# A new order of loads and queues at the head of a four-layer graph kernel, with idle matmuls placed anew

## The chip, the cores and the metric

One Trainium2 chip, all 8 of its cores, two dies of four. Each core runs the same program on its own 16 of the 128 graphs; nothing is exchanged between cores. The metric is the device time of one execution in microseconds (us), which the slowest core sets. A profiled execution shows, for each core, the span from its first to its last instruction; the execution's own time is somewhat longer than the longest span.

## The reference, cut to what matters

Four graph layers, each on a layer norm of x with a relu behind it, each added to x:

```python
h = relu(layernorm(x)); x = x + L0(h, adj)   # learned transition matrix, three hops
h = relu(layernorm(x)); x = x + L1(h, adj)   # graph attention, softmax over one axis, elu
h = relu(layernorm(x)); x = x + L2(h, adj)   # three graph convolutions
h = relu(layernorm(x)); x = x + L3(h, nodemask, adj, adj)   # 8 heads of attention, then W_out
```

x is 128 graphs x 128 nodes x 256 features in fp32, adj 128x128 for each graph, and all weights are fp32 (256x256, the attention's 256x1536 and 512x256). For L0: scores come from `X @ Wv @ aw`, the transition is `A * exp(leaky_relu(scores))` divided by its row sum, and the result is `relu(sum over k of T^k X Wk + bk)`.

## The kernel before, in words

A core works on its 16 graphs in 8 pairs. Every engine has one queue, written out by hand as a list of calls from line 306 (the loads) to the end of `build`: `f_hop2_hi(1)` is the first half of the product "hop 2" for pair 1, and so on. An engine goes through its queue strictly in that order; each call begins with waits on semaphores for its inputs, and the keyword arguments of TensorE's calls are waits for the PSUM bank that it will write (`BANK`, line 149, gives each tile of each pair its bank). So what stands behind a waiting call waits with it.

Weights and activations are split into a high part (fp32r, written by ScalarE, `high_part`, line 508 f.) and a low part (raw minus high, written by VectorE, `low_part`, line 1008 f.), and each product is the sum of three matmuls. A weight is loaded raw by SyncE (`load_weight`, line 266) into an area that a later stage reuses: wq, wk and wv into `area_a`, wout into `area_c`. A split weight is ready when both parts have been written.

The start of pair 1 runs like this. SyncE issues every load on one queue: `load_x` (line 284; from pair 4 on it waits for `x1` of three pairs before), `load_adj` (line 288), `load_masks` (lines 298 and 299: the mask rows broadcast to 128 partitions, and the mask columns, 2 KB moved in elements of one byte). VectorE takes the statistics of x (`f_stats0`, line 958), GpSimd raises them to the power -1/2 (`power`, line 365), VectorE normalises (`f_apply0`, line 971), and TensorE transposes (`f_transpose0`, line 1574) into the bank T_h0, from which ScalarE and VectorE write h0 high and low (lines 528 and 982). `f_hop2_hi`, `f_hop2_lo` multiply h0 by Wk[2], extended by two attention columns. Those columns come from `attention0` (eight matmuls of two columns on `wv_t` and the packed `cols`, both waited for by `att_in`), a constant from `attention_constant` (four such), and the second layer's from `attention1` (eight). `biases` multiplies ones with three rows of biases (`load_bias_rows`, lines 278 to 280).

Then `f_logits0` (line 1670) spreads a column over the rows, ScalarE's `f_exp0` (lines 550 and 554) and VectorE's `f_transition` (lines 1030 to 1039) make the transition matrix, `f_trans_T` (line 1692) transposes it, and `f_agg1`, `f_agg0` apply it on top of `f_hop1` and `f_hop0`, which wait for the splits of k1 and k0. VectorE's `f_hops` and `f_x1` (lines 1047 and 1052) finish layer 0. Layer 1's `f_logits1` (line 1731), `f_exp1` (line 588) and `f_attend1` follow.

TensorE's queue also holds idle matmuls (`keep_clock`): products of a zeroed bf16 tile of 512 columns into a bank of their own, `WARM_UP` (4, line 34) of them at the very start, 8 ahead of `attention0`, 4 ahead of `f_trans_T(1)`:

```python
pe.wait_ge(sem["const_set"], 1)
keep_clock(WARM_UP)
pe.wait_ge(sem["const_set"], 3)
biases()
keep_clock(8)
attention0()
f_transpose0(1)
attention_constant(bias_rows=1)
attention1()
f_hop2_hi(1, att0=1)
```

Of the kernel before, what the change touches and what calls it, by code (L numbers as in the profile page):

```python
# [4 lines left out]
def build(nc, x, adj, adj_t, nodemask, att_cols, l0_wv_t, l0_wk, l0_bk, l1_w, l1_w_t,  # L5
# [28 lines left out]
    WARM_UP = 4  # L34
# [3 lines left out]
    with ctx:  # L38
# [96 lines left out]
        def as_chunks(area, start, width):  # L135
# [14 lines left out]
            "bias": ((0, 1),),  # L150
            "att0": (2,),
            "T_h0": (7, 0, 7, 6, 2, 4, 0, 5),
            "attc": (1,),
# [5 lines left out]
            "TRANS_T": (7, 0, 7, 7, 3, 5, 5, 6),  # L159
# [3 lines left out]
            "H_PRIME": (6, 3, 6, 1, 0, 4, 2, 7),  # L163
            "ZT": (2, 0, 7, 6, 5, 6, 4, 1),
            "Y1": (6, 0, 0, 1, 3, 1, 2, 1),
            "SUP_A": (2, 6, 1, 1, 6, 5, 6, 0),
            "Y2": (4, 2, 6, 3, 7, 0, 6, 6),
            "SUP_B": (6, 4, 3, 3, 2, 5, 3, 2),
            "OUT": (2, 4, 6, 3, 5, 3, 7, 5),
# [16 lines left out]
            "warm": (6,),  # L186
# [74 lines left out]
        def _(sp):  # L261
# [50 lines left out]
            load_w1_t()  # L312
            load_weight("w1")
            load_weight("k0")
            load_x(2)
            load_adj(1)
            load_adj_t(1)
            load_weight("g1")
            load_x(3)
            load_adj(2)  # L320
            load_weight("g2")
            load_weight("wq")
            load_weight("g3")
# [8 lines left out]
            load_masks()  # L332
            load_x(5)
            load_adj(5)
            load_adj(6)
            load_x(6)
            load_adj(7)
            load_adj_t(4)
            load_x(7)
            load_adj(8)  # L340
            load_x(8)
            load_adj_t(5)
            store(1)
            load_adj_t(6)
            load_adj_t(7)
            store(2)
            store(3)
            load_adj_t(8)
# [8 lines left out]
        def _(gp):  # L357
# [13 lines left out]
            def masks(n):  # L371

                for q in range(4):
                    again(gp, f"row_max{q}", n, 2)
                if n == 1:
# [46 lines left out]
            power(1, 2)  # L422
            distance(1)
            power(2, 1)
            x2_bias(1)
            power(1, 3)
            power(0, 5)
            power(0, 6)
            power(1, 4)
            x2_bias(2)  # L430
            power(2, 2)
            masks(1)
            bias(1)
            power(3, 1)
            distance(2)
            power(2, 3)
            power(0, 7)
            x2_bias(3)
            x3_bias(1)
            masks(2)  # L440
            power(2, 4)
            bias(2)
            power(1, 5)
            power(0, 8)
            probs(2, 1)
            masks(3)
            distance(3)
            probs(0, 1)
            x2_bias(4)
            power(1, 6)  # L450
            power(3, 2)
            x3_bias(2)
            bias(3)
            power(3, 3)
            probs(0, 2)
            probs(2, 2)
            power(2, 5)
            x2_bias(5)
            masks(4)
            distance(4)  # L460
            power(1, 7)
            power(2, 6)
            probs(2, 3)
            x3_bias(3)
            bias(4)
            probs(0, 3)
            masks(5)
            power(3, 4)
            distance(5)
            bias(5)  # L470
            x3_bias(4)
            x2_bias(6)
# [3 lines left out]
            power(1, 8)  # L476
            distance(6)
            masks(6)
            power(2, 7)
            x2_bias(7)  # L480
            bias(6)
            x3_bias(5)
            probs(2, 5)
            probs(0, 5)
            power(3, 6)
            x2_bias(8)
            power(2, 8)
            masks(7)
            distance(7)
            bias(7)  # L490
            probs(0, 6)
            probs(2, 6)
            x3_bias(6)
            masks(8)
            distance(8)
            power(3, 7)
            x3_bias(7)
            power(3, 8)
            bias(8)
            probs(0, 7)  # L500
            probs(2, 7)
            probs(0, 8)
            probs(2, 8)
# [3 lines left out]
        def _(act):  # L507
# [179 lines left out]

            high_part("k1", D)
            attention0_hi()
            high_part("k2", D)  # L690
            f_h0(1)
            high_part("w1", D)
            attention1_hi()
            high_part("k0", D)
            f_sup2(1)
            f_row_logit(1)
            f_exp0(1)
            high_part("g1", D)
            f_trans_T(1)
            f_h0(2)  # L700
# [4 lines left out]
            f_exp0(2)  # L705
            f_h0(3)
            high_part("wq", INNER)
            high_part("wk", INNER)
            f_trans_T(2)
            f_h1(1)  # L710
            high_part("g3", D)
            f_agg1(2)
            f_sup2(3)
            f_row_logit(3)
            high_part("wv", INNER)
            f_exp_adj(1)
            f_exp0(3)
            f_logits1(1)
            f_wh(1)
            f_h0(4)  # L720
            f_exp1(1)
            f_trans_T(3)
            f_agg1(3)
            f_neg(1)
            f_elu(1)
            high_part("wout", D)
            f_sup2(4)
            f_h1(2)
# [3 lines left out]
            f_trans_T(4)  # L732
            f_wh(2)
            f_zt(1)
            f_h1(3)
            f_agg1(4)
            f_logits1(2)
            f_h0(5)
            relu_hi(1, 1)
            relu(1, 1)  # L740
            f_sup2(5)
            f_row_logit(5)
            s_sup_a(1)
            f_exp0(5)
            f_exp1(2)
            f_h1(4)
            relu_hi(2, 1)
            relu(2, 1)
            f_neg(2)
            f_elu(2)  # L750
# [200 lines left out]
        def _(dve):  # L951
# [182 lines left out]
            def s_stats3(n):  # L1134
                norm_stats(3, x3, n)
# [1134 lines left out]
```

## Time and profile before

| What | us |
| --- | --- |
| median of 3 runs | 305.43 |
| lowest and highest of them | 305.1 and 305.77 |
| the profiled execution | 306.96 |
| longest span in it (core 1) | 305.0 |
| shortest span in it (core 2) | 301.3 |
| TensorE busy on core 1 | 296.2 |
| VectorE, ScalarE, GpSimd busy on core 1 | 237.9, 193.5, 88.2 |

A page of the profile shows one core's execution; times in it run from that core's first instruction. A busy time counts an engine's own instructions, so a long busy time alone does not say that the engine sets the end; the chain of waits, followed back from the last instruction, does. The timeline lists instructions in order of time, and in brackets how long the engine stood idle before one and what ended that. Matmuls overlap their neighbours, so starts are compared, not lengths added. The row of a load's landing gives the time from its issue to its last byte.

### The profile page before, as it was taken

Reading aid. Unit: us, or ns where it says so; the run is one execution under the profiler, and the core shown is the slowest. Engines: PE = TensorE matmul, PEld = TensorE weight load, DVE = VectorE, ACT = ScalarE, POOL = GpSimd, SP = SyncE. Lnnn points to the kernel's source line nnn. Section 1 sums busy time; section 2 is a strip of 40 time slices with the busy share of each in tenths; the row PEclk is TensorE's granted clock in tenths of the full one; section 3 lists DMA queues with packets and bytes.
Section 4 is the critical chain, followed back from the end, with each engine's and each line's share of the span. In section 5 each row is a group of like instructions: output and inputs, shape, how many; then the busy total and the mean of one; then the engine's idle time right before and its main releaser. Section 6 shows DMA issues by size and latency. Waiting matters only on the chain.

```text
span 305.0 us, 7287 instructions; the slowest of 8 cores (301.3 to 305.0 us)
## 1 busy us (share of the span) xinstructions
PE 296.2 (97%) x2426; PEld 274.2 (90%) x2426; DVE 237.9 (78%) x889; ACT 193.5 (63%) x630; POOL 88.2 (29%) x114
## 2 busy tenths in 40 slices
PE   8898989999999999999999999999999999999995
PEld 3696979898999999999999999999999999999895
DVE  1549999999997797799889745787897878547984
ACT  2235777477885697568368676584685796428671
POOL 1101112214363181023603420244350535122021
PEclk9999999999999999999999999999999999999999
DMA  4970652101120000010001000100010001010002
GB/s 91 273 239 3 184 91 55 52 3 40 31 53 3 2 18 2 0 56 0 19 0 38 1 2 0 46 9 2 3 35 2 2 0 35 2 38 0 2 0 73
DMA packets 14895, 11.49 MB, mean 38 GB/s; under 512 B 2949, under 2 KB 13962, under 8 KB 14858
## 3 DMA queue, kind: packets, MB, share of 16 engines
q1 hardware_dynamic: 14858, 11.03, 13.2%
q8 instruction: 20, 0.33, 0.5%
q14 instruction: 17, 0.14, 0.2%
HBM read 8.93 MB, written 2.10 MB: 36 GB/s over the span
## 4 chain that ended last, share of the span: by engine, by line
PE 87%; DMA 5%; DVE 4%; ACT 1%; issue 1%; SPq 1%; POOL 0%; DVEq 0%; ACTq 0%
PE ps L1560 78%; PE ps L1863 5%; PE ps L1574 3%; DMA area_a<-l_wqkv 2%; DMA x<-x 2%; DVE stats L958 1%; DVE hn L971 1%; PE ps L1731 1%; PE ps L1670 0%; PE ps L1692 0%; ACT ps L550 0%; DVE h_lo L982 0%; POOL rstd L365 0%; ACT wv_hi L509 0%; DVE edge L1030 0%
## 5 line engine op out<-in xcount | busy, mean ns | idle before, releaser
L679 ACT ACTIVATE area_a<-ps,row_max 128x128 f32<-128x128 f32 x128 | 45.6, 393 | 14.7 <-DVE row_max L1158 14.6
L365 POOL TENSOR_TENSOR rstd<-veps,expo 128x2 f32<-128x2 f32 x32 | 24.4, 765 | 81.6 <-DVE veps L966 81.4
L1158 DVE CUSTOM_DVE_ANT_0 ps<-penalty,ps 128x128 f32<-128x128 f32 x128 | 32.7, 324 | 3.9 <-PE ps L1560 3.8
L679 ACT ACTIVATION_READ_ACCUMULATOR area_a<-ps,row_max 128x1 f32 x128 | 29.7, 232 | 0.0
L407 POOL TENSOR_TENSOR area_a<-area_a,inv_exps 128x512 f32<-128x512 f32 x16 | 17.4, 1090 | 40.2 <-DVE inv_exps L1164 39.9
L1560 PE MATMUL ps<-k_lo,h_hi 128*128 128x256 f32 (+1 forms) x96 | 27.9, 300 | 0.0
L1560 PE MATMUL ps<-k_hi,h_hi 128*128 128x256 f32 (+1 forms) x96 | 27.2, 292 | 0.0
L403 POOL TENSOR_TENSOR x_biased<-x,bias_rows 128x512 f32<-128x512 f32 x8 | 10.5, 1318 | 55.8 <-DVE x L1189 55.5
L958 DVE BATCH_NORM_STATS2 stats<-x 128x6 f32<-128x256 f32 x64 | 23.9, 414 | 2.8 <-DMA x<-x 2.6
L1560 PE MATMUL ps<-k_hi,h_lo 128*128 128x256 f32 (+1 forms) x96 | 25.2, 307 | 0.0
L1175 DVE TENSOR_TENSOR area_b<-ps,bias_T 128x512 f32<-128x512 f32 x32 | 21.2, 685 | 3.7 <-PE ps L1863 3.6
L982 DVE SCALAR_TENSOR_TENSOR h_lo<-ps,h_hi 128x512 fp32r<-128x512 f32 x24 | 16.5, 687 | 7.3 <-ACT h_hi L651 5.0
L1560 PEld LDWEIGHTS ps<-k_lo,h_hi 128*128 128x128 f32 x96 | 19.3, 201 | 0.2
L1122 DVE TENSOR_TENSOR y_lo<-y,y_hi 128x256 fp32r<-128x256 f32 x32 | 15.9, 534 | 4.5 <-ACT y L630 4.4
L971 DVE TENSOR_SCALAR hn<-x,mv,rstd 128x256 f32<-128x256 f32 x48 | 18.2, 426 | 1.3 <-POOL rstd L365 0.9
L1560 PEld LDWEIGHTS ps<-k_hi,h_hi 128*128 128x128 f32 x96 | 19.2, 200 | 0.1
L1863 PE MATMUL ps<-ident,area_a 128*128 128x128 f32 x128 | 18.2, 274 | 0.0
L1158 DVE DVE_READ_ACCUMULATOR2_ANT row_max<- 128x1 f32 x128 | 18.1, 141 | 0.0
L1560 PEld LDWEIGHTS ps<-k_hi,h_lo 128*128 128x128 f32 x96 | 17.6, 202 | 0.4 <-DVE zt_lo L1115 0.2
L1560 PE MATMUL ps<-g_lo,y_hi 128*128 128x256 f32 x64 | 16.7, 293 | 0.0
L1560 PE MATMUL ps<-area_c 64*128 64x128 f32 x256 | 16.4, 278 | 0.1
L1560 PE MATMUL ps<-wout_lo,ot_hi 128*128 128x256 f32 x64 | 16.5, 292 | 0.0
(168 smaller groups left out, 945.6 us busy)
## 6 DMA issues: line engine op xcount, KB each, us to landing
x<-x SPq DMA_DIRECT2D x8, 256.0 KB, 5.3
out_x<-x SPq DMA_DIRECT2D x8, 256.0 KB, 2.2
area_a<-l_wqkv SPq DMA_DIRECT2D x3, 512.0 KB, 8.8
adj_ij<-adj SPq DMA_DIRECT2D x8, 128.0 KB, 4.3
adj_ji<-adj_t SPq DMA_DIRECT2D x8, 128.0 KB, 3.0
area_b<-l_wk SPq DMA_DIRECT2D x3, 256.0 KB, 7.5
area_c<-l_w SPq DMA_DIRECT2D x2, 256.0 KB, 7.1
area_c<-l_wout SPq DMA_DIRECT2D x1, 512.0 KB, 7.2
```

What stands on the lines that cost most here:

```text
L365: gp.tensor_tensor(rstd[k][n % 2][:, :], veps[k][n % 2][:, :], expo[:, :], ALU.pow).then_inc(sem[f"rstd{k}"], 1)
L403: gp.tensor_tensor(x3_biased[:, :, :], x3[:, :, :], per_graph(bout_bc), ALU.add).then_inc(sem["x3_biased"], 1)
L407: gp.tensor_tensor(half(exps, q), half(exps, q), half(inv_exps, q).unsqueeze(2).broadcast_to([P, HALF, N]), ALU.mult)\
L679: e = act.activation(half(exps, q)[:, i, :], bank(f"dots{q}", n)[:, i * N:(i + 1) * N], ACT.Exp, bias=half(row_max, q)[:, i:i + 1], scale= ...
L958: b = dve.bn_stats(stats[k][s][:, g, :], src[:, g, :])
L971: dve.tensor_scalar(hn[k][:, g, :], src[:, g, :], mv[k][n % 2][:, g, 0:1], rstd[k][n % 2][:, g:g + 1], ALU.subtract, ALU.mult).then_inc(se ...
L982: dve.scalar_tensor_tensor(low[:, :, :, :].rearrange("p c g n -> p (c g n)"), full, 0.0, high[:, :, :, :].bitcast(fp32).rearrange("p c g n ...
L1122: dve.tensor_tensor(ys[layer][1][:, c, :], y_raw[layer][:, c, :], ys[layer][0][:, c, :].bitcast(fp32), ALU.subtract).then_inc(sem[f"y{laye ...
L1158: last = dve.tensor_tensor_reduce(out=scores, in0=penalty[n % 2][:, q // 2, :], in1=scores, scale=1.0, scalar=CAP, op0=ALU.add, op1=ALU.mi ...
L1175: dve.tensor_tensor(half(attn_T, q), bank(f"PROBS_T{q}", n).rearrange("p (h n) -> p h n", n=N), bias_T[n % 2][:, q // 2, :].unsqueeze(1).b ...
L1560: return pe.matmul(o, lhsT, rhs, start=start, stop=stop, skip_group_check=True)
L1863: last = pe.transpose(bank(f"PROBS_T{q}", n)[:, i * N:(i + 1) * N], half(exps, q)[:, i, :], ident[:, :])
```

## The change

It changes orders and counts alone; no computation is added or left out. On SyncE's queue the first x now leads, and the three bias rows go behind k1; the two mask loads and g3 stand ahead of wout and wv, and wv is the last weight. On TensorE `WARM_UP` is 13, the 8 and the 4 idle matmuls are gone, and 3 stand behind `f_transpose0(1)`; `attention_constant` and `attention0` come first, `biases` goes behind `f_hop2_lo(1)`, and `attention1` behind `f_hop1(1)`. ScalarE's, VectorE's and GpSimd's queues and the table of banks are ordered anew over all pairs. The core of the diff, "..." where lines are left out:

```diff
-    WARM_UP = 4
+    WARM_UP = 13
...
-            load_bias_rows()
+            load_x(1)
             load_columns()
-            load_weight("k1")
-            load_x(1)
             load_wv_t()
             load_weight("k2")
+            load_x(2)
+            load_weight("k1")
+            load_bias_rows()
+            load_weight("k0")
             load_w1_t()
...
             load_weight("wk")
+            load_adj_t(2)
             load_x(4)
             load_adj(3)
+            load_weight("g3")
+            load_masks()
+            load_weight("wout")
             load_weight("wv")
-            load_weight("wout")
-            load_adj_t(2)
+            load_x(5)
...
```

ScalarE, from the second transition on (the calls of the kernel after, in its order): `f_trans_T(2)`, `f_agg1(2)`, `f_h1(1)`, `f_sup2(3)`, `f_row_logit(3)`, `f_exp0(3)`, `f_wh(1)`, `f_logits1(1)`, `high_part("wv")`, `f_exp1(1)`, `f_trans_T(3)`, `f_h0(4)`, `f_agg1(3)`. Before, `high_part("wv")` stood ahead of `f_exp_adj(1)`, `f_exp0(3)` and `f_logits1(1)`. TensorE:

```diff
             keep_clock(WARM_UP)
             pe.wait_ge(sem["const_set"], 3)
-            biases()
-            keep_clock(8)
+            attention_constant()
             attention0()
             f_transpose0(1)
-            attention_constant(bias_rows=1)
-            attention1()
-            f_hop2_hi(1, att0=1)
+            keep_clock(3)
+            f_hop2_hi(1)
             f_hop2_lo(1)
-            f_hop1(1)
-            f_logits0(1, att1_cols=1)
-            f_hop0(1, sup2=1)
-            keep_clock(4)
-            f_trans_T(1, h0_lo=1)
-            f_transpose0(2, bias_rows=1)
+            biases(c0=1)
+            f_logits0(1)
+            f_transpose0(2, sup2=1)
+            f_hop1(1, h0_lo=1)
+            attention1(bias_rows=1)
+            f_trans_T(1)
+            f_hop0(1, sup2=1)
             f_agg1(1)
...
             f_wh_lo(1)
+            f_hop1(3, h1_lo=1)
             f_logits1(1, x1=2)
-            f_hop1(3, sup2=3)
+            f_transpose0(4, wh=1, wh_logits=1)
             f_trans_T(3, trans=3)
-            f_hop0(3, wh=1, wh_logits=1)
+            f_hop0(3, trans_T=2)
             f_agg1(3)
...
```

## Rows read from the trace of the kernel before

**Rows 1.** The page's chain that ended last, core 1, shares by engine.

```profile
PE 87%; DMA 5%; DVE 4%; ACT 1%; issue 1%; SPq 1%; POOL 0%; DVEq 0%; ACTq 0%
```

**Rows 2.** Windows, core 1: stretch, length, engines' busy time, PEclk, DMA share, GB/s.

```profile
12.00:15.00 3.00, 2.67 (x14) 2.55 (x14) 2.14 (x6) 1.81 (x4) 0.07 (x1) 1.00 0.96 280
...
100.00:200.00 100.00, 100.00 (x894) 95.64 (x893) 79.16 (x318) 67.98 (x245) 29.07 (x36) 1.00 0.05 15
```

**Rows 3.** The cores' spans and mean granted clocks.

```profile
core 1: 305.0 us, clock 0.998
core 2: 301.3 us, clock 0.994
```

**Rows 4.** Timeline of TensorE, core 1: start, length, line, operation.

```profile
3.13 1.21 PE L1560 MATMUL ps<-bk_rows,ones 3*128 3x256 f32 x2
...
5.98 3.59 PE L1560 MATMUL ps<-warm 128*128 128x512 bf16 x8
...
10.38 1.87 PE L1560 MATMUL ps<-cols,x 128*128 128x2 f32 x8 [0.81 <-DMA x<-l_wv_t]
12.58 1.12 PE L1574 MATMUL ps<-ident,hn 128*128 128x128 f32 x4 [0.33 <-DVE hn L971]
...
14.20 1.85 PE L1560 MATMUL ps<-cols,x_biased 128*128 128x2 f32 x8
15.91 0.56 PE L1560 MATMUL ps<-k_lo,h_hi 128*128 128x258 f32 x1
...
24.95 1.13 PE L1560 MATMUL ps<-sup,trans_T 128*128 128x256 f32 x4
```

**Rows 5.** Timeline of TensorE, core 2.

```profile
5.97 3.20 PE L1560 MATMUL ps<-warm 128*128 128x512 bf16 x8
...
20.71 1.13 PE L1560 MATMUL ps<-sup,trans_T 128*128 128x256 f32 x4
```

**Rows 6.** Windows, core 2, columns as in rows 2.

```profile
12.00:15.00 3.00, 3.00 (x16) 3.00 (x16) 2.69 (x8) 1.12 (x3) 0.00 (x0) 0.51 0.92 207
```

**Rows 7.** Chain in order of time, core 1: start, length, what.

```profile
0.73 0.36 SPq L278
...
2.75 6.90 DMA x<-x
...
13.69 7.44 PE ps L1560 x36
```

**Rows 8.** DMA to landing, core 2, the load of x(1) issued near 2.7.

```profile
x<-x SPq DMA_DIRECT2D x1, 256.0 KB, 4.9
```

**Rows 9.** Timeline of SyncE's queue, core 1: x(4), mask columns, x(5).

```profile
29.66 0.37 SPq L284 DMA_DIRECT2D x<-x  x1
...
35.47 1.02 SPq L299 DMA_DIRECT2D mask_col_u<-nodemask  x1
40.10 3.18 SPq L284 DMA_DIRECT2D x<-x  x1
```

**Rows 10.** DMA to landing, core 1: x(4), mask rows (issued 34.86), mask columns, x(5).

```profile
x<-x SPq DMA_DIRECT2D x1, 256.0 KB, 3.7
mask_u<-nodemask SPq DMA_DIRECT2D x1, 256.0 KB, 8.0
mask_col_u<-nodemask SPq DMA_DIRECT2D x1, 2.0 KB, 11.5
x<-x SPq DMA_DIRECT2D x1, 256.0 KB, 7.7
```

**Rows 11.** Timeline of ScalarE, core 1: wv's high part, exp1 (1), trans_T (3).

```profile
37.80 1.06 ACT L509 ACTIVATE wv_hi<-area_a 128x1024 fp32r<-128x1024 f32 x1 [0.59 <-DMA area_a<-l_wqkv]
...
42.53 0.40 ACT L588 ACTIVATE edge<-edge,neg_max 128x128 f32<-128x128 f32 x1
...
43.32 0.36 ACT L509 ACTIVATE trans_T<-ps 128x256 f32<-128x256 f32 x1
```

**Rows 12.** Timeline of TensorE, core 1: logits1 (1), agg1 (3).

```profile
40.35 0.40 PE L1731 MATMUL ps<-ident,wh_logits 128*128 128x128 f32 x2 [0.82 <-DVE wh_logits L1076]
...
43.73 1.13 PE L1560 MATMUL ps<-sup,trans_T 128*128 128x256 f32 x4
```

More of the change, by code:

```diff
@@ L725, in _ @@
             f_elu(1)
-            high_part("wout", D)
+            f_h1(2)
             f_sup2(4)
-            f_h1(2)
+            f_exp_adj(1)
             f_row_logit(4)
@@ L732, in _ @@
             f_trans_T(4)
+            f_zt(1)
             f_wh(2)
-            f_zt(1)
+            f_agg1(4)
+            high_part("g3", D)
+            f_logits1(2)
             f_h1(3)
-            f_agg1(4)
-            f_logits1(2)
             f_h0(5)
@@ L741, in _ @@
             f_sup2(5)
+            f_exp1(2)
             f_row_logit(5)
+            f_exp0(5)
             s_sup_a(1)
-            f_exp0(5)
-            f_exp1(2)
-            f_h1(4)
+            high_part("wout", D)
             relu_hi(2, 1)
@@ L753, in _ @@
             s_sup_b(1)
+            f_trans_T(5)
             f_exp1(3)
-            f_trans_T(5)
             f_h0(6)
@@ L1275, in _ @@
             s_stats3(1)
+            low_part("wout", D)
+            s_apply3(1)
             f_pos(3)
-            f_hops(5)
-            s_apply3(1)
             f_cap(4)
@@ L1933, in _ @@
             f_agg0(3)
-            f_hop2_hi(4, trans_T=2, masked1=1)
             f_hop2_lo(4)
-            f_transpose1(2, trans_T=3)
-            f_hop0(4, agg1=1)
+            f_wh_hi(2, h0_lo=4, agg1=3)
             f_logits0(4, sup2=4)
-            f_wh_hi(2, wh=1, wh_logits=1, x2=1)
+            f_hop0(4, sup2=4)
             f_wh_lo(2)
-            f_hop1(4, x1=3)
-            f_aggregate(1, sup2=4)
-            f_trans_T(4, h1_lo=2)
-            f_transpose1(3, agg1=3)
+            f_hop1(4, h1_lo=2)
@@ L1945, in _ @@
+            f_trans_T(4, h0_lo=3)
+            f_aggregate(1, trans=4)
             f_agg1(4)
-            f_first_hi(1, wh=2, wh_logits=2)
+            f_first_hi(1, trans_T=4)
             f_logits1(2, wh=2, wh_logits=2)
-            f_wh_hi(3, trans=4, agg1=4)
+            f_first_lo(1)
+            f_transpose1(3, agg1=4)
             f_transpose0(5, zt_lo=1)
             f_agg0(4)
-            f_first_lo(1)
-            f_hop2_hi(5, h1_lo=3, trans_T=4)
+            f_hop2_hi(5, x2=1, wh=2, wh_logits=2)
@@ L1962, in _ @@
-            f_attend1(2, masked1=2)
-            s_support_b_hi(1, trans=5)
-            f_logits1(3, h1_lo=4)
-            f_transpose0(6, y2=1)
+            s_support_b_hi(1, h0_lo=5)
+            f_hop1(5, trans=5)
+            f_logits1(3, y2=1)
             s_support_b_lo(1)
             f_wh_hi(4, wh=3, wh_logits=3)
+            f_trans_T(5, h1_lo=4)
             f_wh_lo(4)
-            f_trans_T(5, x2=2)
-            s_third(1, masked1=3)
+            f_transpose0(6, x2=2)
             f_agg1(5)
-            f_attend1(3, sup_b=1)
+            s_third(1, trans_T=5)
@@ L1973, in _ @@
+            f_attend1(3, masked1=3)
+            f_hop1(6, h0_lo=6)
+            f_hop2_hi(6, agg1=5, sup_b=1)
+            f_hop2_lo(6)
+            f_logits1(4, wh=4, wh_logits=4)
             f_agg0(5)
-            f_hop2_hi(6, x3=1, agg1=5)
-            f_hop2_lo(6)
-            f_logits1(4, trans_T=5)
-            f_hop1(6, h0_lo=6)
             s_transpose3(1, wh=4, wh_logits=4)
+            f_aggregate(2, sup2=6)
             f_logits0(6, sup2=6)
-            f_aggregate(2, wh=4, wh_logits=4)
@@ L2028, in _ @@
-            s_transpose_p(3, 1, attn_T0=1)
-            s_transpose_p(1, 1, trans=7)
-            f_logits1(5, sup_b=3)
+            f_logits0(7, y2=3)
+            s_queries_hi(2, wh=5, wh_logits=5, attn_T0=1)
+            s_keys(2, h3_lo=2, sup2=7)
+            f_logits1(5, h1_lo=6)
+            s_transpose_p(3, 1, trans=7)
+            s_transpose_p(1, 1, sup_b=3)
+            s_queries_lo(2)
             f_trans_T(7, k_01=2, k_23=2)
-            s_queries_lo(2)
-            s_attend(0, 1, trans_T=7, attn_T3=1)
+            s_attend(0, 1, k_01=2, k_23=2, attn_T3=1)
@@ new lines, in _ @@
+            s_support_b_hi(4, exps0=2)
+            s_transpose_p(1, 2, v=2)
+            f_wh_hi(6, v=2, exps2=2)
+            f_wh_lo(6)
+            s_transpose3(3, attn_T1=2)
+            s_support_b_lo(4)
+            f_agg0(7)
+            s_transpose_p(2, 2, agg1=7)
+            f_logits1(6, x2=5)
+            s_queries_hi(3, y2=4, h3_lo=3)
+            s_third(4, wh=6, wh_logits=6)
+            s_transpose_p(0, 2, attn_T2=2)
+            s_transpose_p(3, 2, x1=7)
+            s_keys(3, wh=6, wh_logits=6, sup_b=4)
@@ L2107, in _ @@
+            s_support_a_lo(6)
+            s_keys(4, ot1_lo=3, y2=5)
+            s_third(5, trans=8)
+            f_trans_T(8, q=4)
+            s_dots(0, 4, q=4, sup_a=6, ot0_lo=3, k_01=4, k_23=4)
             s_dots(1, 4)
@@ L2109, in _ @@
             s_project_lo(1, 3)
-            s_project_hi(0, 3, k_01=4, k_23=4)
-            f_logits1(7, trans_T=8)
+            s_project_hi(0, 3, sup_b=5)
             s_project_lo(0, 3)
             f_hop0(8, x4_1=3)
-            s_second(6, x4_0=3)
-            s_values(0, 4, exps3=4, exps0=4)
-            f_hop1(8, x3=5)
+            s_second(6, exps3=4)
+            f_hop1(8, x4_0=3)
+            s_values(0, 4, trans_T=8, x3=5)
+            s_values(1, 4)
+            f_logits1(7, exps1=4)
```

880 lines of the change are left out of this document (430 added, 450 removed), and 44 rows, old and new, of the table BANK.

## The prediction

> **What bounds the kernel now.** I read the chain of waits first: 87% of it is TensorE [rows 1]. Then the windows: from 100 to 200 us TensorE has no gap, 894 matmuls in 100 us [rows 2]. The steady part is a fixed amount of TensorE work that the change only reorders, so I count it as unchanged. What can differ lies at the start, and two cores of the same execution price it. agg1 (1), the first matmul on the transposed transition, starts at 24.95 on core 1 and at 20.71 on core 2 [rows 4, 5]; the spans are 305.0 and 301.3 [rows 3]. What remains behind that matmul is 305.0 - 24.95 = 280.05 on the one and 301.3 - 20.71 = 280.6 on the other. So a microsecond won ahead of agg1 (1) is a microsecond of the span, and a new hole behind it is one lost.
>
> The start itself is a chain: x(1) is issued at 2.75 and lands 6.90 later, at 9.65 [rows 7]; norm, transposes at 12.58, attention1's columns at 14.20, hop2 at 15.91 [rows 4].
>
> The other number to read there is TensorE's pace. The 36 matmuls from 13.69 take 7.44, 0.207 each [rows 7]; at 256 columns that is the lower level, 1.2 GHz (the clock column says 1.00 ahead of the first recorded change, so durations decide). Later 0.112 is usual [rows 2], the upper level, 2.4 GHz. On core 1 the eight idle matmuls took 3.59, the lower level; on core 2 3.20, so the clock rose there during them [rows 4, 5]. It did not last: from 12 to 15 core 2's granted clock is 0.51 [rows 6], after columns of attention and transposes.
>
> **The change, part by part.** All sums are for core 1 of the profiled execution, 306.96 = span 305.0 + 1.96 around it; the median of the runs is 305.43, 1.53 less, and I take that off at the end.
>
> *Loads.* TensorE's first real call now needs wv_t, the second large load; before, x(1) was second and landed at 9.65. The queue issues from 0.73, and between two issues lie 0.4 to 0.5 [rows 7, 9]. x and the columns go ahead of wv_t, so it is issued near 1.65, 1.1 earlier than x was. With the same time to landing it lands at 8.55. Ends: 9.65, if the first loads are slow whenever they are issued, and 1.65 + 4.9 = 6.55 with core 2's landing [rows 8]. x itself leads, and its norm is then hidden under this wait.
>
> *TensorE ahead of hop2.* Thirteen idle matmuls at 3.59 / 8 = 0.45 [rows 4] last from about 1.3 to at most 7.2, inside the wait: nothing. Then the twelve attention columns, 12 x 0.207 = 2.5, the transposes 1.1 [rows 4], and the three idle matmuls 1.3, which cover ScalarE's h0. k2's split waits for the third load and is done under them. hop2 starts at 8.55 + 4.9 = 13.45, 2.45 earlier than 15.91. If that cover were gone, k2's late landing would show here.
>
> *From hop2 to agg1 (1).* Before: 24.95 - 15.91 = 9.04. The change moves two things into this stretch which stood in the wait for loads: biases, 5.98 - 3.13 = 2.85, and attention1, 15.91 - 14.20 = 1.7 [rows 4]. At the lower level the new list is hop2 2.5, biases 2.85, logits 0.4, transposes (2) 1.1, hop1 2.5, attention1 1.7, trans_T 0.4, hop0 2.5: 13.95. Behind hop2 that is 11.45, at the upper level half, 5.7, and then some 0.4 of waiting for VectorE's transition. So agg1 (1) starts between 13.45 + 13.95 = 27.4 (lower throughout), 22.05 (upper from the end of hop2) and 20.9 (upper from hop2's start): +2.45, -2.9 or -4.05 against 24.95. Which one decides the forecast. On core 1 the clock stayed low through idle matmuls, biases, attention columns and transposes and rose only during an unbroken run of hop2 and hop1 [rows 4, 7]. The change breaks that run: hop2's twelve matmuls are followed by biases, logits, transposes, and hop1's twelve by attention1. Eight cores start independently, and the slowest sets the time. I take 26.0, **+1.05**: the clock rises on the slowest core only in or just behind hop0.
>
> The Trainium skill ("TensorE: Matmul & The Clock Gate", section "The HAM clock gate") states that the throttled state is the default and that activity releases it. By that rule alone thirteen idle matmuls in a row would bring the clock up before x has been used, and the time would be that of the third rival, C, 303.5. Core 2 agrees that idle matmuls raise it and shows that it is given back before hop2 is done.
>
> *From agg1 (1) to agg1 (3).* Before: 43.73 - 24.95 = 18.8 [rows 4, 12]. hop1 (3) now stands ahead of logits1 (1), which had a hole of 0.82 [rows 12], and transposes (3) ahead of logits0 (2). I take **-1.2**; ends 0 and -1.5.
>
> *The weight wv.* ScalarE's queue now has wv's high part between f_logits1 (1) and f_exp1 (1), and behind these f_trans_T (3), which agg1 (3) needs. On SyncE wv is issued behind x(4), which waits for x1 (1), and behind adj (3), g3, both mask loads and wout; before it was third. What is due: agg1 (3) stands 43.73 - 29.66 = 14.1 behind x(4)'s issue [rows 9, 12], with the holes filled about 13.5. wv's high part takes 1.06, exp1 43.32 - 42.53 = 0.8, the copy and its signal 0.45 [rows 11]: 2.3. So wv must land within 11.2 of x(4)'s issue; before it was there after 37.80 - 29.66 = 8.1 [rows 9, 11]. What it meets: x(4) lands after 3.7, g3 and the mask rows (0.5 MB at 280 GB/s [rows 2]) add 1.9. The mask columns landed at 35.47 + 11.5 = 47.0, 4.1 behind the mask rows' 42.9, and x(5), issued at 40.10, only at 47.8 [rows 9, 10]: what is queued behind those single bytes waits for them. Then wout and wv, 1.05 MB, 3.7. Sum 3.7 + 1.9 + 4.1 + 3.7 = 13.4, so TensorE waits 2.2 at agg1 (3). Lower end 0; upper: the columns landed 17.3 behind x(4) before, with 1.2 MB more ahead (4.3), so wv would come after 17.3 - 4.3 + 3.7 = 16.7 less x(5)'s 0.9 overlap, a wait of 4.6. I take **+2.1**, near the lower sum, since the issues come closer together now. VectorE's low part of wv waits with it; f_apply1 (2) behind that is not due until hop2 (4) has run.
>
> *The rest.* Reordered calls with their old durations under a TensorE without gaps: 0. The banks are a renaming: 0, unless one comes free late, which the steady windows would show.
>
> Sum: +1.05 - 1.2 + 2.1 = +1.95, so 308.9 for an execution like the profiled one and **307.4** against the median.
>
> **The rivals.** A *wv lands in time* (the mask columns pass quickly, or spread over other engines' rings than wv's): the 2.1 falls away, 305.3, no change. For it: some margin in my 13.4; against: x(5). B *the first loads are slow whenever issued*, so that leading the queue brings nothing: wv_t at 9.65, 1.1 more, 308.5. For it: core 1's first large loads needed 6.9 where x(4) needed 3.7 [rows 7, 10]. C *the clock rises by the end of hop2 and stays* on all cores: 22.05 in place of 26.0, 307.4 - 3.95 = 303.45, say 303.5. For it: core 2's rise; against: what follows hop2 is what core 2 fell on. D, **the other side**: C and wv in time, 301.4. It decides by two points: hop1 (1) already at the upper level on every core, and wv within 11.2 of x(4).
>
> **How the numbers follow.** My forecast has 0.45, A 0.14, B 0.10, C 0.17, D 0.14. Faster by over 0.2% (0.6 us, about what a measurement of this kernel can tell from no change) are C and D: 0.31. A is the same: 0.14. The forecast and B are slower: 0.55. The range is to hold 8 in 10. Upwards it takes in B and most of wv's upper end, 307.4 + 2.4 = 309.8; downwards C and the upper part of D, 302.0. The likeliest case alone spans 305.8 to 309.8.
>
> **What would show it.** Right: biases between hop2 and logits0 at the lower level and hop1 (1) at 0.2 a matmul on the slowest core, agg1 (1) near 26; a wait of ScalarE for wv's DMA ahead of wv_hi, of 1.5 or more, and a hole of TensorE of about 2 ahead of agg1 (3). wv_t landing near 8.5 on the slowest core confirms the first term. Wrong: agg1 (1) below 23 on all cores, or wv_hi without a DMA ahead of it. New holes behind 60 us would refute the unchanged rest.

## The result, and the profile after

The kernel after takes 309.91 us (median of its runs, the lowest 309.01) where the kernel before took 305.36 beside it: a ratio of 1.015, 95% interval 1.0107 to 1.0193. Medians and ratios, here and below, leave out executions in a slower state that falls on some runs of these kernels (here one of four, 315.54). The kernel after is 4.55 us slower; forecast was 2.0 slower. The profiled execution is the one of 309.91. Its spans (a line of the view of the cores, then the page's chain that ended last) stand against [rows 3] and [rows 1]:

```profile
core 2: 308.0 us, clock 0.988
core 7: 304.6 us, clock 0.988
```

```profile
PE 76%; DVE 9%; DMA 4%; ACT 3%; issue 3%; SPq 3%; POOL 1%; DVEq 0%; ACTq 0%; POOLq 0%
```

TensorE's share of the chain fell from 87% to 76%; VectorE has 9% where it had 4%, ScalarE and SyncE's queue 3% each where they had 1%. The timeline of TensorE on core 2, the slowest, says where. It answers to [rows 4, 5, 12]:

```profile
1.30 5.68 PE L1561 MATMUL ps<-warm 128*128 128x512 bf16 x13 [1.30 <-POOL warm L411]
6.82 0.50 PE L1561 MATMUL ps<-cols 128*128 128x2 f32 x4
...
8.54 0.81 PE L1561 MATMUL ps<-warm 128*128 128x512 bf16 x3
9.48 0.36 PE L1561 MATMUL ps<-k_lo,h_hi 128*128 128x258 f32 x1
...
11.09 0.69 PE L1561 MATMUL ps<-bk_rows,ones 3*128 3x256 f32 x2
11.63 1.02 PE L1561 MATMUL ps<-x,ones 1*128 1x256 f32 x4
...
17.85 1.02 PE L1561 MATMUL ps<-sup,trans_T 128*128 128x256 f32 x4
...
33.88 0.41 PE L1693 MATMUL ps<-ident,edge 128*128 128x128 f32 x2 [0.46 <-DVE edge L1040]
...
41.99 2.08 PE L1561 MATMUL ps<-sup,trans_T 128*128 128x256 f32 x4 [6.26 <-ACT trans_T L510]
43.86 1.91 PE L1561 MATMUL ps<-wh,edge 128*128 128x256 f32 x4
```

The start is faster than forecast: agg1 (1) stands at 17.85 on the slowest core, 7.1 earlier than the 24.95 of before [rows 4], and at 17.3 to 18.8 on all eight. Then TensorE stands for 6.26 us ahead of agg1 (3), and the four matmuls behind that stall take 2.08 where before they took 1.13 [rows 12]. ScalarE's timeline on the same core names what it waits for, against [rows 11]:

```profile
39.85 1.06 ACT L510 ACTIVATE wv_hi<-area_a 128x1024 fp32r<-128x1024 f32 x1 [6.22 <-DMA area_a<-l_wqkv]
...
41.58 0.36 ACT L510 ACTIVATE trans_T<-ps 128x256 f32<-128x256 f32 x1
```

TensorE had transposed trans_T (3) at 33.88 (the row L1693 above); ScalarE copies it only at 41.58, since the copy stands behind wv's high part in its queue. On the eight cores that wait lasts 3.5 to 6.2 us. The timeline of SyncE's queue and the view of loads to landing, against [rows 9, 10], show why wv is late:

```profile
22.26 0.37 SPq L284 DMA_DIRECT2D x<-x  x1
...
25.38 0.44 SPq L299 DMA_DIRECT2D mask_col_u<-nodemask  x1
25.86 4.61 SPq L266 DMA_DIRECT2D area_c<-l_wout  x1
30.51 2.27 SPq L266 DMA_DIRECT2D area_a<-l_wqkv  x1
```

```profile
area_c<-l_wout SPq DMA_DIRECT2D x1, 512.0 KB, 12.6
area_a<-l_wqkv SPq DMA_DIRECT2D x1, 512.0 KB, 9.3
...
mask_col_u<-nodemask SPq DMA_DIRECT2D x1, 2.0 KB, 10.0
```

The issue behind the mask columns (wout's) takes 4.61 us, where two issues elsewhere lie 0.5 apart, so wv is issued only at 30.51 and lands 9.3 later, at 39.8: 17.5 behind x(4)'s issue. What the DMA engines move from 22 to 42 us, in GB/s, 40 slices of 0.5 us:

```profile
GB/s 16 0 82 145 333 222 25 84 135 311 150 102 90 45 115 29 0 0 0 0 1 0 0 0 27 232 270 320 297 258 303 353 370 232 184 181 97 39 0 0
```

From 30 to 34 they move nothing to speak of, while wout (issued by 30.5) and then wv (by 32.8) stand queued, 0.5 MB each. The same view of 30 to 34 alone counts what went through:

```profile
DMA packets 1721, 0.00 MB, mean 0 GB/s; under 512 B 1721, under 2 KB 1721, under 8 KB 1721
```

1721 packets in less than 0.005 MB are under 3 bytes each in the mean: the single bytes of the columns. Behind that hollow wout and wv go through at 230 to 370 GB/s. Last the windows of core 2 (stretch, length, busy time of PE, PEld, DVE, ACT, POOL, granted clock, DMA share, GB/s):

```profile
30.00:40.00 10.00, 5.27 (x44) 4.86 (x42) 5.53 (x23) 2.31 (x8) 1.06 (x2) 1.00 0.59 152
40.00:50.00 10.00, 8.01 (x34) 7.19 (x35) 5.49 (x13) 5.26 (x13) 0.00 (x0) 0.66 0.03 8
...
100.00:200.00 100.00, 99.03 (x887) 94.26 (x886) 79.19 (x315) 66.15 (x235) 30.00 (x36) 1.00 0.05 16
```

In the ten microseconds behind the stall the granted clock is 0.66: it fell to its lower level near the stall's end, at 40.9, and was back only near 47.7. And the steady stretch, without a gap before [rows 2], has lost 1.0 us of TensorE.

Three stretches sum it up, each from the start of one matmul to that of the next. Between agg1 (1) and agg1 (3) TensorE's two queues hold the same calls in another order, so the stretches compare. The third column is the first experiment, in which wv is not late; the slowest core of each:

| Stretch | before, core 1 | after, core 2 | wv first, core 1 |
| --- | --- | --- | --- |
| to agg1 (1) | 24.95 | 17.85 | 18.94 |
| agg1 (1) to agg1 (3) | 18.78 | 24.14 | 18.00 |
| agg1 (3) to the end | 261.27 | 266.01 | 262.96 |
| span | 305.0 | 308.0 | 299.9 |

So 7.1 are won, 5.4 are lost at the stall, and 4.7 more are lost behind it. The theory to test (T1): the loss is the order of SyncE's loads, through ScalarE's queue and then the clock. Rivals: the other reordering costs by itself (T2); it is the bytes of g3 and wout and not the masks (T3); the early gain is chance (T4).

### The profile page after: what moved, and what is told of

Read it like the earlier page. It is cut to its first block, busy times and chain, and to the rows that moved or that the text cites. A ratio compares the mean times of both kernels' runs of the same rounds, so it can differ in the third digit from the quotient of the medians.

```text
span 308.0 us, 7283 instructions; the slowest of 8 cores (304.6 to 308.0 us)
## 1 busy us (share of the span) xinstructions
PE 293.8 (95%) x2426; PEld 271.4 (88%) x2426; DVE 236.8 (77%) x889; ACT 192.7 (63%) x630; POOL 89.3 (29%) x114
## 4 chain that ended last, share of the span: by engine, by line
PE 76%; DVE 9%; DMA 4%; ACT 3%; issue 3%; SPq 3%; POOL 1%; DVEq 0%; ACTq 0%; POOLq 0%
PE ps L1561 69%; PE ps L1864 4%; DMA area_a<-l_wqkv 3%; PE ps L1575 3%; SPq L266 2%; ACT area_a L680 2%; DVE stats L959 1%; DMA out_x<-x 1%; DVE hn L972 1%; DVE h_lo L983 1%; DVE x L1053 1%; DVE ps L1048 1%; DVE area_b L1176 1%; DVE mv L964 0%; PE ps L1693 0%
## 5 line engine op out<-in xcount | busy, mean ns | idle before, releaser
L365 POOL TENSOR_TENSOR rstd<-veps,expo 128x2 f32<-128x2 f32 x32 | 25.6, 803 | 120.9 <-DVE veps L967 120.6
L680 ACT ACTIVATE area_a<-ps,row_max 128x128 f32<-128x128 f32 x128 | 45.3, 397 | 14.8 <-DVE row_max L1159 14.8
L680 ACT ACTIVATION_READ_ACCUMULATOR area_a<-ps,row_max 128x1 f32 x128 | 30.5, 238 | 0.0
L972 DVE TENSOR_SCALAR hn<-x,mv,rstd 128x256 f32<-128x256 f32 x48 | 19.9, 459 | 5.1 <-POOL rstd L365 4.8
L1561 PEld LDWEIGHTS ps<-k_lo,h_hi 128*128 128x128 f32 x96 | 18.8, 196 | 1.1 <-issue 1.0
L1561 PEld LDWEIGHTS ps<-k_hi,h_hi 128*128 128x128 f32 x96 | 18.8, 196 | 0.1
L1561 PEld LDWEIGHTS ps<-k_hi,h_lo 128*128 128x128 f32 x96 | 16.7, 190 | 0.4
L1561 PEld LDWEIGHTS ps<-area_c 64*128 64x128 f32 x256 | 15.0, 188 | 1.6 <-issue 1.4
L1561 PE MATMUL ps<-h_hi,wq_lo 128*128 128x256 f32 x64 | 16.3, 293 | 0.0
```

Of the source, the lines that this page charges most:

```text
L365: gp.tensor_tensor(rstd[k][n % 2][:, :], veps[k][n % 2][:, :], expo[:, :], ALU.pow).then_inc(sem[f"rstd{k}"], 1)
L680: e = act.activation(half(exps, q)[:, i, :], bank(f"dots{q}", n)[:, i * N:(i + 1) * N], ACT.Exp, bias=half(row_max, q)[:, i:i + 1], scale= ...
L972: dve.tensor_scalar(hn[k][:, g, :], src[:, g, :], mv[k][n % 2][:, g, 0:1], rstd[k][n % 2][:, g:g + 1], ALU.subtract, ALU.mult).then_inc(se ...
L1561: return pe.matmul(o, lhsT, rhs, start=start, stop=stop, skip_group_check=True)
```

## The experiments

Ratios are to the kernel before, run beside each, with 95% intervals. In none is computation left out; some add idle matmuls or leave some out.

### wv and wout ahead of g3 and the masks

```diff
-            load_weight("g3")
-            load_masks()
-            load_weight("wout")
             load_weight("wv")
+            load_weight("wout")
+            load_weight("g3")
+            load_masks()
             load_x(5)
```

> The kernel after, with wv and wout issued right behind adj (3), and g3 and the masks behind them. T1 (the loss is the order of loads: the mask columns hold up SyncE's next issue and what is queued behind them, so wv comes late, ScalarE stands and TensorE with it): ScalarE finds wv there or waits under 1 us, the 6.3 us hole ahead of agg1 (3) shrinks to under 0.5, the clock does not fall at 41, and of the 7.1 us won ahead of agg1 (1) most reaches the end: 298 to 301 us. T2 (the queues reordered behind 45 us cost it, whatever wv does): the hole goes, but the end gains only the hole itself or less, 304 to 307 us. T4 (the first loads and the clock of the start differ by chance from run to run): agg1 (1) back at 21 to 25, and no gain over the kernel before.

301.75 us, ratio 0.9851 (0.9804 to 0.9899): 1.5% faster than before, from three lines moved, and a little above the 298 to 301 expected. On SyncE's queue and in the landings of core 1, then on TensorE:

```profile
24.28 1.39 SPq L266 DMA_DIRECT2D area_a<-l_wqkv  x1
```

```profile
area_a<-l_wqkv SPq DMA_DIRECT2D x1, 512.0 KB, 6.9
```

```profile
18.94 1.02 PE L1561 MATMUL ps<-sup,trans_T 128*128 128x256 f32 x4
...
36.94 1.13 PE L1561 MATMUL ps<-sup,trans_T 128*128 128x256 f32 x4
...
50.86 1.16 PE L1575 MATMUL ps<-ident,hn 128*128 128x128 f32 x6 [0.32 <-DVE hn L972]
...
147.19 0.67 PE L1575 MATMUL ps<-ident,hn 128*128 128x128 f32 x4 [0.53 <-DVE hn L972]
...
166.54 0.63 PE L1864 MATMUL ps<-ident,area_a 128*128 128x128 f32 x4 [0.25 <-DVE area_a L1169]
...
184.61 2.06 PE L1561 MATMUL ps<-area_c 64*128 64x128 f32 x32 [0.18 <-issue]
...
279.07 0.63 PE L1864 MATMUL ps<-ident,area_a 128*128 128x128 f32 x4 [0.21 <-ACT area_c L659]
```

wv lands 31.2 - 23.4 = 7.8 behind x(4)'s issue, the stall and the low clock behind it are gone. T1 holds. T4 falls: in this run and the six others below that keep this start, agg1 (1) stands at 17.2 to 20.0 on all cores. T2 holds in part: the last five rows are holes that before had not (beyond 45 us its timeline marks one, of 0.66 at 45.5); they are 1.5 us together, and the same five are in the kernel after. Behind agg1 (3) this run takes 262.96 - 261.27 = 1.7 longer than before: 0.8 of it is these holes less that one, 0.4 the stretch behind the last matmul (4.08 against 3.66), and the rest no row shows. That the new queues cost these 1.7 is read from the trace; no run undoes their order alone.

### Only the masks behind wv; only the weights behind wv; the masks ahead of wv in the kernel before

The kernel after with the masks moved, then with the weights moved:

```diff
             load_weight("g3")
-            load_masks()
             load_weight("wout")
             load_weight("wv")
+            load_masks()
```

```diff
-            load_weight("g3")
             load_masks()
-            load_weight("wout")
             load_weight("wv")
+            load_weight("wout")
+            load_weight("g3")
```

and the kernel before with the masks moved:

```diff
             load_adj(3)
+            load_masks()
             load_weight("wv")
             load_weight("wout")
             load_adj_t(2)
             load_adj_t(3)
             load_adj(4)
-            load_masks()
```

> The kernel after, with the two mask loads moved behind wv and nothing else; g3 and wout are still ahead of wv. T1 (mask columns): SyncE's issues of wout and wv take 0.5 to 1 us each and not 4.6 and 2.3, wv lands some 9 us behind x(4)'s issue (3.7 for x, 1.3 MB at 280 GB/s 4.7) in place of 17.5, the hole goes, and the time is that of the run with wv first, within 1 us. Rival T3 (bytes: g3 and wout ahead of wv delay it, 0.75 MB at 280 GB/s or 2.7 us): wv still waits 3 us or more, the time is 2 us or more above the run with wv first.

> The kernel after, with g3 and wout moved behind wv; both mask loads are still directly ahead of wv. T1 (mask columns): wv's issue now is the one that takes some 4.6 us, and wv lands 14 to 16 us behind x(4)'s issue: a hole of 3.5 to 5 us remains ahead of agg1 (3), the clock falls again, 306 to 309.5 us. T3 (bytes of g3 and wout): wv lands 0.75 MB or 2.7 to 4 us earlier than in the kernel after and the hole is under 2.5 us, 303 to 305 us.

> The kernel before, with the two mask loads moved ahead of wv, wout and both adj_t, and nothing else. T1 (mask columns): wv's issue takes over 4 us, wv lands 14 to 16 us behind x(4)'s issue where it was there after 8.1, ScalarE waits 6 us or more for it, TensorE stands 4 to 6 us near 45 us, and the clock falls behind that: 310 to 314 us. T2 (other changes): wv is late by under 2 us and the time stays within 1.5 us of the kernel before.

Masks behind wv: 302.44, 0.9888 (0.9819 to 0.9957); in the profiled execution, 301.97, no core has a stall. Weights behind wv, with the masks still ahead: 306.78, 1.0021 (0.9989 to 1.0053); the issue of wv now is the long one, 4.16 on the slowest core, wv lands 15.2 behind x(4), and ScalarE's wait is 1.5 to 3.8 over the cores, mostly under the hole of 3.5 to 5 expected. Masks moved ahead in the kernel before: 311.76, 1.0211 (1.0103 to 1.0318), a loss of the same kind without anything else of the change. ScalarE and TensorE there, core 1, where wv waited 0.59 before [rows 11]:

```profile
41.83 1.06 ACT L509 ACTIVATE wv_hi<-area_a 128x1024 fp32r<-128x1024 f32 x1 [5.89 <-DMA area_a<-l_wqkv]
```

```profile
45.79 0.66 PE L1692 MATMUL ps<-ident,edge 128*128 128x128 f32 x2 [4.87 <-DVE edge L1039]
```

The masks are the larger part; g3 and wout ahead of wv cost some too (without them 1.0021 against the 1.015 of the kernel after).

### Idle matmuls inside the stall

```diff
             f_hop0(3, trans_T=2)
+            fill_stall(24, sup2=3)
             f_agg1(3)
```

`fill_stall` is `keep_clock` into the bank that H_PRIME (1) will use.

> The kernel after, its loads unchanged, with 24 idle matmuls on TensorE between hop0 (3) and agg1 (3), about 5.1 us at the upper level (0.21 each), where TensorE stands 6.3 us on core 2. wv stays as late as it is. If the low clock behind the stall is what costs the 3.0 us that the kernel after has more behind agg1 (3) than the run with wv first (266.0 against 263.0): agg1 (3) still at 41 to 42.5, the clock up through 40 to 50, the four matmuls of agg1 (3) in 1.1 and not 2.1, and 306 to 307.5 us. Rival, the 3.0 us come from late loads and holes behind the stall and not from the clock: the clock stays up, and the time stays at 309 to 311 us.

307.39, 1.0048 (1.002 to 1.0076), 1% less than the kernel after. TensorE on core 4, the slowest:

```profile
37.46 5.13 PE L1561 MATMUL ps<-warm 128*128 128x512 bf16 x23
43.23 1.13 PE L1561 MATMUL ps<-sup,trans_T 128*128 128x256 f32 x4 [0.64 <-ACT trans_T L510]
```

The stall is nearly as long (agg1 (1) stands at 19.51, so 23.72 to agg1 (3) against 24.14), but agg1 (3) takes 1.13, and 306.4 - 43.23 = 263.2 remain behind it, as in the run with wv first and not 266.0. So the low clock behind the stall is 3 us of the loss on the slowest core; over all eight, 264.7 to 266.4 remain in the kernel after and 262.6 to 263.2 here. The Trainium skill ("TensorE: Matmul & The Clock Gate", section "HAM oscillation — how this bites in real kernels") describes the same course for another kernel: TensorE stands for a DMA, is throttled again, and the work behind the wait runs at the lower rate; the trace of the kernel after, where TensorE stands for the DMA by way of ScalarE, agrees, with 2.08 against 1.13 for the same four matmuls.

### The wait moved off the path, the loads left late

wv's high part goes from ahead of `f_exp1(1)` to behind `f_exp_adj(1)` on ScalarE, its low part from ahead of `f_apply1(2)` to behind `f_x1(3)` on VectorE; SyncE's order stays that of the kernel after.

> The kernel after, its loads unchanged, with wv's high part moved down ScalarE's queue (from ahead of exp1 (1) to behind exp_adj (1)) and its low part down VectorE's queue (from ahead of apply1 (2) to behind x1 (3)). If the loss is only that a waiting call stands ahead of exp1 (1) and trans_T (3): wv lands as late as in the kernel after (16 to 18 us behind x(4)'s issue) and nobody waits for it; no hole ahead of agg1 (3), the clock stays up, 301 to 302.5 us, like the run with wv first. Rival, the late loads cost by themselves (x(5), adj (4) behind the masks): new holes between 45 and 60 us, 303.5 us or more.

302.7, 0.9896 (0.986 to 0.9931), an interval that meets that of the run with wv first. wv still lands 11.5 to 16.2 us behind x(4)'s issue (14.9 to 17.5 in the kernel after). On the slowest core its high part now starts without a wait, and ahead of agg1 (3) nothing waits for it:

```profile
42.58 1.06 ACT L510 ACTIVATE wv_hi<-area_a 128x1024 fp32r<-128x1024 f32 x1
```

So a late load costs what stands behind its first user in that user's queue.

### Fewer idle matmuls; x not leading

```diff
-    WARM_UP = 13
+    WARM_UP = 4
-            keep_clock(3)
```

> The run with wv first, with 4 idle matmuls at the start in place of 13 and without the 3 behind the transposes. If the idle run is what brings the clock up before x is used: without it attention0, transposes and hop2 (1) run at the lower level, the clock rises only during hop1 (1) or hop0 (1), agg1 (1) is at 21 to 25 and not at 17.3 to 18.9, and the time is 304 to 308 us. Rival, the order alone does it (x first, biases out of the way) and the products raise the clock as soon as they run: agg1 (1) under 20 and 301.5 to 303 us.

> The run with wv first, but with the first loads in the order of the kernel before (bias rows, columns, k1, x(1), wv_t, k2), x(2) behind them; TensorE's order and its 13 idle matmuls stay. If the leading x brings part of what was won at the start (my first term, 2.45 us at hop2): wv_t lands 2 to 3 us later, TensorE stands 3 to 4 us behind the idle matmuls, which may also bring the clock down, agg1 (1) at 20.5 to 24 in place of 17.3 to 18.9, and 304 to 307 us. Rival, the idle matmuls and the order of TensorE's queue alone do it, the loads were hidden: agg1 (1) within 0.7 of the run with wv first, 301.5 to 302.5 us.

Both start from the run with wv first (0.9851). Few idle: 308.64, 1.005 (1.0016 to 1.0085). x not leading: 306.37, 1.0007 (0.9983 to 1.0031). Each part is needed; without either the whole gain is gone. The profiled executions lie 2.3 and 1.1 us under these medians. TensorE without the idle matmuls, core 5:

```profile
1.30 1.89 PE L1561 MATMUL ps<-warm 128*128 128x512 bf16 x4 [1.30 <-POOL warm L411]
7.71 0.99 PE L1561 MATMUL ps<-cols 128*128 128x2 f32 x4 [4.52 <-DMA x<-l_wv_t]
...
23.91 1.02 PE L1561 MATMUL ps<-sup,trans_T 128*128 128x256 f32 x4
```

and with the old order of first loads, core 0:

```profile
9.33 0.67 PE L1561 MATMUL ps<-cols 128*128 128x2 f32 x4 [2.61 <-DMA x<-l_wv_t]
...
12.45 1.49 PE L1561 MATMUL ps<-warm 128*128 128x512 bf16 x3
...
22.78 1.02 PE L1561 MATMUL ps<-sup,trans_T 128*128 128x256 f32 x4
```

In the second, wv_t is there at 9.33 and not near 7.0; TensorE stands 2.61 behind its idle matmuls, and the clock goes with it: the three idle matmuls that follow take 1.49, the lower level, where the kernel after had 0.81 on core 2.

### Idle matmuls in the kernel before, and then without the gap

First `WARM_UP` = 13 alone; then also:

```diff
             attention0()
+            keep_clock(4)
             f_transpose0(1)
             attention_constant(bias_rows=1)
             attention1()
+            keep_clock(1)
```

> The kernel before, with 13 idle matmuls at the start in place of 4, the 8 and the 4 kept, and nothing else. If a long idle run brings the clock up and it then stays, whatever stands behind it: biases, attention columns and hop2 (1) run at the upper level, agg1 (1) is 3 to 5 us earlier than 24.95 (20 to 22, x still lands at 9.6), and the time is 301 to 303 us. Rival, what my prediction assumed, that biases, attention columns and transposes bring the clock down again: agg1 (1) at 23 to 26 on the slowest core, 304.5 to 306.5 us.

> The kernel before with 13 idle matmuls at the start, and 4 more between attention0 and the transposes and 1 behind attention1; loads and the other order as before. In the run with 13 alone the clock was up from 7 and fell near 12.9, behind a wait of 1.25 us for VectorE and among attention columns and transposes, and the time did not move. If that stretch is what took the gain: with idle matmuls in the wait the clock holds, hop2 (1) runs at 0.12 a matmul from 14, agg1 (1) is at 20 to 21.5 on all cores and the time 302 to 303.5 us. Rival, the columns and transposes alone bring it down (my prediction's reading of core 2): granted low again from 13 to 20, agg1 (1) at 23 or later, 305 to 307 us.

13 alone: 306.37, 0.999 (0.9958 to 1.0022), nothing. Without the gap: 303.51, 0.9911 (0.9879 to 0.9944). The transposes of the first kernel on core 1, with the wait ahead of them, then windows of the slow stretch, the first kernel on core 1, the second on core 6, columns as above:

```profile
12.34 0.76 PE L1574 MATMUL ps<-ident,hn 128*128 128x128 f32 x4 [1.25 <-DVE hn L971]
```

```profile
12.00:15.00 3.00, 2.66 (x17) 2.54 (x18) 2.25 (x7) 1.21 (x4) 0.00 (x0) 0.77 1.02 313
15.00:20.00 5.00, 5.00 (x24) 5.00 (x24) 2.63 (x10) 1.56 (x5) 0.69 (x1) 0.50 0.96 293
```

```profile
12.00:15.00 3.00, 2.63 (x23) 2.46 (x23) 2.48 (x9) 1.70 (x4) 0.00 (x0) 1.00 0.91 252
15.00:20.00 5.00, 5.00 (x39) 4.24 (x37) 3.42 (x17) 2.57 (x8) 0.70 (x1) 1.00 0.87 256
```

With 13 idle matmuls the clock was up, and all eight cores lost it again between attention0 and hop2, where TensorE waited 1.25 us for VectorE among attention columns and transposes. Four idle matmuls in that wait and one behind attention1 held it on all eight, and agg1 (1) came at 19.8 to 21.3. So the columns and transposes do not always bring the clock down; in the kernel after, too, seven of eight cores kept it through them. Whether the wait or the run of thin products took it in the first of these two kernels is not separated, since the idle matmuls of the second went into both.

### Two tries to better the run with wv first

16 idle matmuls in place of 13, and 2 more between attention0 and the transposes:

> The run with wv first, with 16 idle matmuls at the start in place of 13, to cover the 1.0 to 1.4 us in which TensorE waits for wv_t. If that gap is what lets the clock fall again on the slowest core (core 1 there: granted low between 8 and 11.4, hop2 (1) at 0.2 a matmul, agg1 (1) at 18.94 against 17.3 to 18.2 on the others): agg1 (1) under 18.3 on all cores and 300.5 to 301.5 us. Rival, the fall comes from the attention columns and transposes whatever stands ahead of them: no change, 301.5 to 302 us, or later by up to 0.6 if the idle matmuls outlast the load.

> The run with wv first, with 2 idle matmuls between attention0 and the transposes (0.42 us at the upper level). If the clock of the slowest core falls there for want of dense matmuls between the idle run and hop2 (1): it holds on all cores, agg1 (1) is under 18.3 on the slowest, and 300.5 to 301.5 us. Rival, the wait for wv_t ahead of attention0 alone decides: core by core as before, the two cost their 0.4 us, 301.8 to 302.5 us.

302.44, 0.9877 (0.9848 to 0.9906), and 303.02, 0.9903 (0.9872 to 0.9933): neither is better than 0.9851. In the first, core 7 still lost the clock (agg1 (1) at 19.74), in the second cores 1 and 7 (21.43 and 19.48). The length of the wait for wv_t does not tell which core loses it: in the first, core 7 waited 0.71 and lost it, core 1 waited 1.18 and kept it; in the second, core 7 waited 0.78 and lost it, core 0 waited 0.94 and kept it. What decides is open. The best version remains the run with wv first.

### Which masks, and which queue

The columns alone issued by ScalarE, behind wq's high part; and the columns alone behind wv on SyncE:

> The kernel after, with the load of the mask columns alone issued by ScalarE (behind wq's high part, near 24.6, where SyncE issued it at 25.4) and not by SyncE; the mask rows and all else stay. If the single bytes hold up what is queued behind them on SyncE's own queue: wout's and wv's issues take under 1 us each, wv lands 9 to 11 us behind x(4)'s issue, no hole ahead of agg1 (3), 301 to 303 us. Rival, they hold up the DMA engines themselves, whatever queue they are on: SyncE's issues pass, but wv still lands 14 us or more behind x(4), the hole stays above 3 us, 306 to 310 us; ScalarE may be held at its issue as well.

> The kernel after, with the mask columns alone moved behind wv on SyncE's queue; g3, the mask rows and wout stay ahead of wv. If the columns (single bytes) are the cause and not the mask rows: SyncE's issues of wout and wv pass in 0.5 to 1.7 us, wv lands under 10 us behind x(4)'s issue, no hole ahead of agg1 (3), and the time is within 1 us of the run with both masks behind wv: 302 to 303.5 us. Rival, the mask rows (a broadcast to 128 partitions, 0.25 MB) or the sum of bytes are a good part: wv lands 12 us or more behind x(4), a hole of 2 us or more stays, 304 us or more.

On ScalarE's queue: 310.12, 1.0128 (1.009 to 1.0167), no better than the kernel after. SyncE's issues pass (wout 0.43, wv 0.5 to 1.74), yet ScalarE's timeline shows wv there in time on core 1 (first row) and late on core 6 (second), with 1.7 to 5.4 of waiting on the other six:

```profile
34.49 1.06 ACT L509 ACTIVATE wv_hi<-area_a 128x1024 fp32r<-128x1024 f32 x1
```

```profile
40.46 1.06 ACT L509 ACTIVATE wv_hi<-area_a 128x1024 fp32r<-128x1024 f32 x1 [5.86 <-DMA area_a<-l_wqkv]
```

From issue to landing wv took 14.8 us on core 6 and 8.7 on core 1; with the columns behind it, in the next run, it took 7.9 to 10.6. So the bytes hold up what the DMA engines do for the other queue as well; the Trainium skill ("DMA: Bandwidth & Descriptors", section "Issuing engines are not separate DMA queues") says that DMAs of all issuing engines end up on the same 16 and interleave there, and this run agrees. Why the cores differ so much, and one does not wait at all, is open.

Columns alone behind wv on SyncE: 305.53, 1.0006 (0.9972 to 1.004), between the kernel after and the run with both masks behind. In the profiled execution (303.46, 2.1 us under the median) the issues pass in 0.5 and the stall ahead of agg1 (3) is 0 to 2.2 us. wv lands 14.9 to 17.5 us behind x(4)'s issue in the kernel after, 11.2 to 13.5 here and 9.0 to 10.8 with both masks behind. So the columns are the larger part of the delay, and the mask rows ahead of wv cost some too. In time the two steps, 1.015 to 1.0006 and that to 0.9888, are too near each other to say which is larger.

## Why the prediction was wrong in size

The direction was right, and so was the cause named for it, ScalarE waiting for a late wv ahead of trans_T (3); the time lies above the upper end of 309.8. The terms were off in both directions, and that their sum kept its sign is luck: the start came out 8.15 us better than forecast, the other terms together 9.15 worse. What put the time too high is the size of wv's wait and the clock behind it, which the sum left out.

**The start, +1.05 forecast, -7.1 measured.** This is the step that failed in sign. Of the 8.15 us between the forecast 26.0 and 17.85, 1.7 is wv_t's landing (8.55 forecast; it landed 4.0 us behind its issue on core 2 and 5.1 on core 1, where I had taken the 6.90 of x on core 1, and TensorE starts on it at 6.82 and 6.91, near the lower end of 6.55), 2.25 is the stretch to hop2 (4.9 forecast at the lower level, 2.66 at the upper), and 4.2 is hop2 to agg1 (1) (12.55 forecast, 8.37). The last two are the clock: it came up during the idle run, and biases, attention columns and transposes did not bring it down on seven of eight cores; on core 1 it fell near 8.3 and was back by 11.7. I read core 2's window of 0.51 [rows 6] as "columns and transposes bring it down" and did not look at what else stood just ahead of that stretch, a wait for VectorE:

```profile
10.40 0.76 PE L1574 MATMUL ps<-ident,hn 128*128 128x128 f32 x4 [0.44 <-DVE hn L971]
```

The two runs on the kernel before show that the columns and transposes can pass with the clock up; what brought it down on core 2 stays open. What the Trainium skill ("TensorE: Matmul & The Clock Gate", section "The HAM clock gate") states, weighed in the prediction, that activity releases the clock, was the better guide; rival C's condition held. "Wrong: agg1 (1) below 23 on all cores" came true. Two readings in that part were loose without harm: some twelve of the 36 matmuls at 0.207 [rows 7] are attention columns of two and not of 256 (the wide ones among them do start 0.21 apart), and the earliest agg1 (1) adds up to 20.8 and not 20.9.

**wv's wait, +2.1 forecast, +6.1 measured** (24.14 against 18.00). The mechanism was right, the size was not. wv landed 17.5 behind x(4)'s issue, not 13.4, and beyond the upper end, 16.7 less 0.9 or 15.8: my sum put the columns at 4.1 on the DMA engines and let the issues pass at 0.5 each; in fact SyncE itself stood 4.61 at the next issue, and wv's own issue took 2.27 more. The sign of that was in the trace of before: x(5), behind the columns there, took 3.18 to issue where x(4) took 0.37 [rows 9]. I read its landing and not its length.

**What a stall does to the clock, not in the sum, +3.05 measured.** 266.01 against 262.96 behind agg1 (3); the run with idle matmuls in the stall gives it back. This is a term that I put at nothing, without a reason.

**agg1 (1) to agg1 (3), -1.2 forecast, -0.8 measured** (18.00 against 18.78, where wv is in time). **The rest, 0 forecast, +1.7 measured**: the new holes and the end, as far as rows show it. "New holes behind 60 us would refute the unchanged rest" came true.

Against the span of 305.0: -7.1 - 0.8 + 6.1 + 3.05 + 1.7 = +2.95, the span of 308.0 within rounding. The remaining 1.6 of the 4.55 in the medians is that the profiled execution of before lay 1.6 above its median, and that of after at it. Rival D, "C and wv in time", was priced at 301.4; with wv in time the kernel took 301.75. Its two conditions held, and the forecast had paired them wrongly; that the times are so near is partly luck. D had agg1 (1) at 22.05 and the run had it at 18.94, and the 1.7 of the rest and the 1.53 taken off for the median made up for most of that.

## What to carry to other kernels

A load of single-byte elements is priced by how long it holds the queue behind it, not by its bytes: put it behind every load that something on the path will wait for, and place no user of a late load ahead of work that TensorE needs. A stall of TensorE can cost twice, itself and the low clock behind it, so count both (not every stall does: with the columns alone behind wv, one of 2.18 us on core 1 left agg1 (3) at 1.13). Idle matmuls paid here only where the clock held from them to the first dense product; check that on every core. When part of a change wins and another part loses, undo the losing part by itself before judging the change: here three moved lines turn 1.5% slower into 1.5% faster.

## What the runs showed of the hardware

2 KB of mask columns held SyncE's next issue for 4.2 to 4.7 us on the slowest cores of three kernels (4.61, 4.16, 4.73; 2.6 to 5.4 over all their cores), and left the DMA engines nearly empty for 4 us with wout and then wv queued. From ScalarE's queue they held SyncE's issues of the two weights for 1.74 at most, and wv still took up to 14.8 us to land. The same thirteen idle matmuls were worth nothing in one order (0.999) and, with four more in a wait of 1.25 us and one behind attention1, 0.9% (0.9911).
